# Second attention scores on 32 rows of the TensorE array instead of 128

## The edit

The matmuls of the second scores take only the head's own 32 partitions of `ka` and `qa`, and are placed on the quarter of the array's rows that begins at that partition (`tile_position` with a row offset). The two heads of a unit lie on two different quarters and write different banks of PSUM, as before. Nothing else is changed; the zeros in `ka` stay, since the first scores use them.

```diff
                                 wait(pe, s["exp_r"], H * b + h - 1)
+                                at = slice(ROWS * j, ROWS * (j + 1))
                                 for q in range(QT):
-                                    last = nc.tensor.matmul(ps_st[a][:, q * S:(q + 1) * S], ka[bp][:, g, j, q * P:(q + 1) * P], qa[bp][:, g, :], start=True, stop=True)
+                                    last = nc.tensor.matmul(ps_st[a][:, q * S:(q + 1) * S], ka[bp][at, g, j, q * P:(q + 1) * P], qa[bp][at, g, :],
+                                                            start=True, stop=True, tile_position=(at.start, 0))
                                 last.then_inc(s["st_ps"], 1)
```

## The program it belongs to

```python
q_c = q - q.mean(axis=-1, keepdims=True)
k_c = k - k.mean(axis=-1, keepdims=True)
cov = jnp.einsum('bhqd,bhkd->bhqk', q_c, k_c) / d
q_var = (q_c * q_c).sum(axis=-1, keepdims=True) / (d - 1)
k_var = (k_c * k_c).sum(axis=-1, keepdims=True) / (d - 1)
var = jnp.einsum('bhqo,bhko->bhqk', q_var, k_var) / d
attn = jax.nn.softmax(cov + var, axis=-1)
out = jnp.einsum('bhqk,bhkd->bhqd', attn, v)
...
x = x + _L0_attn_ref(_layernorm(x, axis=-1), L0_attn_Wq, L0_attn_Wk, L0_attn_Wv, L0_attn_Wo)
x = x + _L0_ffn_ref(_layernorm(x, axis=-1), L0_ffn_Wg, L0_ffn_W1, L0_ffn_b1, L0_ffn_W2, L0_ffn_b2, L0_ffn_Ws1, L0_ffn_bs1, L0_ffn_Ws2, L0_ffn_bs2)
```

## Where the time went without the edit

| what | before |
|---|---|
| time, median of 3 runs | 582.35 us (582.03 to 582.72) |
| the profiled execution: time, span | 585.09 us, 583.2 us |
| TensorE busy, whole span | 494.9 us (85%) |
| TensorE busy in 220 to 300 us | 73.77 of 80 us, granted clock 1.00 |
| VectorE, ScalarE, GpSimd busy, whole span | 388.0, 321.6, 270.8 us |
| first scores L689 | 256 matmuls, 89.0 us busy |
| second scores L702 | 512 matmuls, 79.3 us busy, 273 ns median of one |
| product with v, L714 | 1024 matmuls, 69.5 us busy |

### Profiler output for the unedited kernel

One profiled execution on the slowest core, in us unless ns is written; L12 is line 12 of the kernel. 1 busy time (PEld: TensorE's weight loads), 2 busy tenths in 40 slices (PEclk: granted clock), 3 DMA queues, 4 the chain that ended last, 5 costly groups with the idle time before them and its releaser, 6 DMA issues.

```text
span 583.2 us, 14658 instructions
## 1 busy us (share of the span) xinstructions
PE 494.9 (85%) x4178; PEld 349.9 (60%) x4178; DVE 388.0 (67%) x1257; ACT 321.6 (55%) x727; POOL 270.8 (46%) x526
## 2 busy tenths in 40 slices
PE   3667999999889999999899877998899999999900
PEld 2222455555555555555555444987699999999900
DVE  5558776787788778777877745457565655556346
ACT  1213777667766676767676667353345444454533
POOL 4445303445644563455435545253025666666620
PEclk9987999999999999999999999898899999999965
DMA  8272331342222212221232100002302222222157
GB/s 260 61 223 54 99 89 42 88 119 68 57 58 77 72 46 62 73 71 42 72 82 59 35 12 15 20 10 84 85 22 81 67 75 81 70 77 68 45 173 259
DMA packets 63100, 45.94 MB, mean 79 GB/s; under 512 B 8787, under 2 KB 58555, under 8 KB 63052
## 3 DMA queue, kind: packets, MB, share of 16 engines
q1 hardware_dynamic: 58508, 36.92, 22.5%
q0 software_dynamic: 4544, 8.44, 4.4%
HBM read 25.19 MB, written 20.78 MB: 79 GB/s over the span
## 4 chain that ended last, share of the span: by engine, by line
PE 41%; issue 22%; POOL 16%; DVE 9%; DMA 5%; SPq 3%; POOLq 2%; ACT 1%; DVEq 0%; ACTq 0%
PE ps L1090 15%; PE ps L1079 4%; PE ps L1080 4%; PE ps L1081 4%; PE ps L714 3%; POOL xrows L434 3%; DVE negmax L942 3%; PE ps L689 3%; PE ps L702 2%; POOL t L401 2%; POOL y L404 2%; POOL t L403 2%; POOL t L402 2%; DMA ka<-dk 1%; DMA xs<-L_attn_x 1%
## 5 line engine op out<-in xcount | busy, mean ns | idle before, releaser
L942 DVE TENSOR_REDUCE negmax<-ps 128x2 f32<-128x512 f32 x256 | 171.4, 680 | 69.8 <-PE ps L689 67.3
L499 ACT ACTIVATE probs<-ps 128x512 f32<-128x512 f32 x256 | 138.6, 595 | 46.4 <-PE ps L702 46.0
L689 PE MATMUL ps<-ka,qa 128*128 128x512 bf16 x256 | 89.0, 396 | 17.4 <-DVE negmax L942 9.9
L702 PE MATMUL ps<-qa,ka 128*128 128x256 bf16 x512 | 79.3, 274 | 6.6 <-DMA qa<-mT 6.0
L434 POOL DMA_INDIRECT xrows<-xrow,slot x64 | 63.7, 996 | 20.5 <-issue 20.5
L714 PE MATMUL ps<-probs,vx 128*32 128x256 f32 x1024 | 69.5, 385 | 0.0
L1310 POOL DMA_INDIRECT orows<-vx,probs x40 | 42.1, 1053 | 51.3 <-DVE vx L1248 41.2
L702 PEld LDWEIGHTS ps<-qa,ka 128*128 128x128 bf16 x512 | 45.2, 100 | 31.1 <-ACT probs L499 12.2
L401 POOL TENSOR_TENSOR t<-y 128x2 f32<-128x2 f32 x48 | 9.7, 202 | 111.4 <-DVE y L827 105.7
L689 PEld LDWEIGHTS ps<-ka,qa 128*128 128x128 bf16 x256 | 24.1, 98 | 55.0 <-DVE negmax L942 40.2
L1310 POOL DMA_INDIRECT orows<-vx,ka x38 | 39.8, 1046 | 21.4 <-DVE vx L1248 13.3
(11 more groups left out here) (206 smaller groups left out, 1130.7 us busy)
## 6 DMA issues: line engine op xcount, KB each, us to landing
qa<-dq SPq DMA_DIRECT2D x32, 128.0 KB, 2.1
ka<-dk SPq DMA_DIRECT2D x128, 32.0 KB, 1.9
probs<-xrows SPq DMA_DIRECT2D x20, 129.0 KB, 2.2
ka<-xrows SPq DMA_DIRECT2D x19, 129.0 KB, 2.2
dq<-qk_parts SPq DMA_DIRECT2D x16, 128.0 KB, 2.3
dk<-qk_parts SPq DMA_DIRECT2D x16, 128.0 KB, 2.4
w1f<-L_ffn_W SPq DMA_DIRECT2D x1, 2048.0 KB, 9.0
records<-L_ffn_W SPq DMA_DIRECT2D x8, 256.0 KB, 3.3
```

Source lines behind the costliest of these rows:

```text
L499: nc.scalar.activation(probs[g % 2][:, 2 * (k % 2) + a, :, :].rearrange("p q t -> p (q t)"), ps_st[a], ACT.Exp).then_inc(s["exp_r"], 1)
L689: nc.tensor.matmul(ps_s1[q][:, :, :], qa[par][:, g, q * P:(q + 1) * P], ka[par][:, g, j:j + 2, :], start=True, stop=True).then_inc(s["s1_p ...
L702: last = nc.tensor.matmul(ps_st[a][:, q * S:(q + 1) * S], ka[bp][:, g, j, q * P:(q + 1) * P], qa[bp][:, g, :], start=True, stop=True)
L942: nc.vector.tensor_reduce(negmax[:, q, 2 * u:2 * u + 2], ps_s1[q], AX.X, ALU.max, negate=True).then_inc(s["max_r"], 1)
```

## A guess before measuring

TensorE's own work, with one loop through GpSimd, was taken to set the pace. Partition changes less overlap cost 1.3 us a batch, about 0.6 after waits, times 16 batches +10 us: 592 us, 579 to 604 for 8 times in 10.

## On the chip

The edit cost 0.66% of the run time.

The changed kernel takes 587.06 us (median of 20 runs, 581.36 to 590.37), the kernel before 582.19 us on the same chips (20 runs, 579.96 to 585.63). The ratio is 1.0066, with a 95% interval of 1.0047 to 1.0084. The ratio is one of means and leaves out one run counted as slow (590.37 us), so it says slower by about 4 us where the medians are 4.9 apart.

A forecast was written before the change was run, and what follows sets the result against it.

The forecast's parts named there:

- That the matmuls of two heads on different rows overlap: Second scores: the second head's first matmul runs beside the first head's second, 0.32 us, a gain of 0.11 a unit.
- The price of a change of partition: Entering and leaving the second scores: +0.07 us in four units of a batch, +0.25 in the other four, together 1.3.
- That TensorE's own work sets most of the pace, and waits absorb half of a change: From 100 to 350 us TensorE is busy 73.77 of 80; waits of 0.8 us a batch absorb perhaps half.
- The rival that the forecast named: Changing rows in the second scores drains nothing; 0.11 us of 128 units saved, about 574 us; faster by over 0.2% 0.22.

## Review

### Why the prediction had the direction and not the reason

The forecast was 592 us, 10 us slower, by the cost of changing the array's partition in every unit. The kernel before took 582.19 us and the changed one 587.06, and that cost has no part in it that shows: the loss is a fall of TensorE's granted clock in the last ten units of attention. That the direction came out was luck.

- **That the matmuls of two heads on different rows overlap.** Right, and under-sized. The forecast had three steps of 0.107 us in place of four; the trace shows two pairs, two steps. From the start of the second scores to the start of the product with v, 0.53 us became 0.32.
- **The price of a change of partition.** This step failed by its size. It was estimated from the product with v (four fp32 tiles side by side) as 0.18 us for the entry and 0.36 for a round trip, and the sum made +0.07 us of each unit with that product and +0.25 of each other one, 1.3 us more a batch. Measured from start to start, the entry cost 0.07 to 0.10 us, and a round trip about 0.25: the entry, a gap of 0.10 behind the second scores and 0.06 behind the next group. The two steps saved are worth about 0.21. So a unit of the first kind became shorter, 0.80 us before and 0.70 after, from the transposes ahead of the second scores to the product with v, and one of the second kind came out about even, 1.02 and 1.04 us. That makes 4 x (-0.10) + 4 x 0.02, about -0.3 us a batch. The forecast's 0.36 held 0.15 us that it took for fill and drain inside the group of products; the measured round trip is smaller by 0.11.
- **That TensorE's own work sets most of the pace, and waits absorb half of a change.** The waits absorbed nearly all. From 110 to 315 us TensorE was busy 184.58 us in a kernel with 128 rows in the loop and 181.57 in the changed one, and ten batches took 196.41 us after 196.77. The spare time became waits: 2.7 us for ScalarE's exponentials, where the other kernel shows none, and 0.8 us more for GpSimd's rows. (A batch passes in 19.7 us by these ten, and not in 18 to 19; the sum doesn't use it.)
- **The clock.** No term of the sum held it, and within what the runs resolve it is the whole loss. In the last ten units of attention, where the first scores have run out, TensorE waits between short groups. With the second scores cut from four steps to two, the granted clock fell to half (1.2 GHz) from about 342.6 to 366.5 us, where the kernel before kept full clock until 364. The way from the loop to the experts grew from 28.88 to 34.59 us. With 32 rows in these ten units alone, the kernel was slower by 0.53% (0.21 to 0.85%). With 32 rows everywhere else, the time was that of before (ratio 0.9993, 0.9961 to 1.0024). With the whole change and two unread 512-column matmuls added to each of the ten units, the clock stayed full and the time was 581.70 us, 0.35% under that of before. Whether the clock answered to the shorter time of the 32-row matmuls or to their fewer rows, these runs don't separate.

The rival that the forecast named, a change of rows that drains nothing and saves 14 us, is also refuted: entering costs 0.07 to 0.10 us and leaving about 0.16, and what is saved doesn't reach the pace.

The Trainium skill, "TensorE: Matmul & The Clock Gate", Part 1, says that the chip sets the array's clock by how busy it has been recently. The runs agree in this: from 335 to 365 us the changed kernel was granted 0.63 on the mean, and 1.00 with the added matmuls. The busy time of the profile doesn't tell it, though: at half clock it counts 5.00 of 5.00 us from 355 to 360 us, as each matmul takes longer.

### What to carry to other kernels

Making TensorE's work shorter where TensorE isn't the limit can cost its clock, and then all its work around gets slower, as here by 5.7 us in the last ten units; look at the granted clock stretch by stretch, in the thin tails of a pipeline above all, before a packing is called free. If a shorter form is wanted in a full loop, leave the longer one in the tail, or fill the tail with matmuls whose results nobody reads: both took the loss away here (ratios 0.9993 and 0.9965 to the kernel before). Where two traces are compared by their waits, count the records of the matmuls first: with 36 of them missing, a kernel with an unchanged loop showed 8.6 us of a wait that was 5.2 us with all of them there. And take the price of a change of the array's partition from the starts of neighbouring instructions, not from the length of a group that has its own fill and drain.

### What the runs showed of the hardware

- Four matmuls issued head by head on two different quarters of the rows started as two pairs 0.12 us apart, and not in three steps, though the two matmuls of one head stand next to each other in the program. In 106 of 128 units each pair held one matmul of each head: the third of the program started ahead of the second.
- Entering 32-row matmuls cost 0.07 to 0.10 us by the starts behind matmuls with 128 columns of weights and nothing behind those with 16 (0.53 us in both kernels); returning to 128 rows cost a gap of about 0.10 us and 0.06 at the next group.
- The kernel before waited 1.63 us on a transfer up to 342.54 us and the changed one 1.64 us on the same transfer up to 341.45 us; the first kept full clock behind it and the second lost it, so the length of a wait alone did not decide. The fall lasted about 24 us in the changed kernel's execution and 14 in that of the kernel with 32 rows in the last ten units alone.
